# A grouped graph layer as a straight program over ten half-group items

**Trace summary.** How to read it: one execution, slowest core, us unless ns; L and a number is a source line. 1 busy time by engine, 2 the same in 40 slices (tenths; PEclk the granted TensorE clock), 3 DMA queues, 4 the chain that set the end, 5 groups by cost and what they waited for, 6 DMA issues and landing times. The chain is left out here.

```text
span 3297.4 us, 59314 instructions
## 1 busy us (share of the span) xinstructions
PE 2527.4 (77%) x17102; PEld 2145.4 (65%) x17102; DVE 1969.8 (60%) x7147; ACT 1352.5 (41%) x3993; POOL 882.2 (27%) x880
## 2 busy tenths in 40 slices
PE   5863999156579479999999759993762998958877
PEld 4653999145579467777777649992551774447777
DVE  6675355343645868888888743543577982256523
ACT  3422777111169442222222226662652662224433
POOL 0117755400073400000000176555432330032100
PEclk9976999677679789999999669996875999968799
DMA  4331444200424322233332223332110220000044
GB/s 129 122 124 69 136 120 118 80 0 0 110 90 114 93 80 101 102 120 120 123 136 75 65 75 115 110 106 69 49 30 17 96 102 30 0 16 0 0 128 131
DMA packets 249451, 271.82 MB, mean 82 GB/s; under 512 B 41332, under 2 KB 202100, under 8 KB 249204
## 3 DMA queue, kind: packets, MB, share of 16 engines
q1 hardware_dynamic: 227444, 222.67, 21.4%
q0 software_dynamic: 21760, 46.18, 4.6%
HBM read 183.81 MB, written 81.27 MB: 80 GB/s over the span
## 5 line engine op out<-in xcount | busy, mean ns | idle before, releaser
L644 ACT ACTIVATE top_hidden<-top_ps_up,top_b_up 128x128 f32<-128x128 f32 x960 | 274.9, 369 | 100.7 <-PE top_ps_up L573 94.7
L1512 PE MATMUL _scan_ps_reset_candidate<-x,ident 128*128 128x256 f32 (+1 forms) x822 | 260.8, 402 | 1.8 <-PEq L84 1.8
L573 PE MATMUL top_ps_up<-top_rows_t,top_w_up_here 128*128 128x128 f32 x1920 | 257.8, 278 | 0.8 <-ACT top_rows_t L627 0.6
L581 PE MATMUL top_ps_out<-top_w_down,top_hidden 128*128 x1920 | 253.5, 275 | 2.2 <-ACT top_hidden L644 1.4
L522 POOL DMA_INDIRECT top_rows_back<-sorted_out,top_slot x192 | 189.1, 985 | 205.3 <-DMA sorted_out<-top_out 123.0
L500 POOL IOTA top_expert_number_int<- 128x8 int32 x2 | 0.3, 138 | 902.0 <-POOLq L84 902.0
L573 PEld LDWEIGHTS top_ps_up<-top_rows_t,top_w_up_here 128*128 128x128 f32 x1920 | 237.0, 194 | 1.9 <-ACT top_rows_t L627 1.6
L581 PEld LDWEIGHTS top_ps_out<-top_w_down,top_hidden 128*128 128x128 f32 x1920 | 233.5, 192 | 2.9 <-issue 2.9
L813 DVE TENSOR_TENSOR top_out<-top_ps_out,top_b_down 128x128 f32<-128x128 f32 x240 | 69.5, 290 | 224.9 <-PE top_ps_out L581 223.7
L573 PE MATMUL glu_ps_up<-glu_rows_t,glu_w_up_here 128*128 128x128 f32 x1408 | 190.3, 278 | 5.3 <-DVE glu_hidden L803 2.8
L573 PEld LDWEIGHTS glu_ps_up<-glu_rows_t,glu_w_up_here 128*128 128x128 f32 x1408 | 172.3, 193 | 8.7 <-ACT glu_rows_t L627 4.8
(11 more groups left out here) (490 smaller groups left out, 6686.2 us busy)
## 6 DMA issues: line engine op xcount, KB each, us to landing
recur_adj_adj<-adj_band_scaled SPq DMA_DIRECT2D x32, 896.0 KB, 4.6
slice_weights<-make_sw SPq DMA_DIRECT2D x32, 512.0 KB, 2.6
spread_sw<-slice_weights SPq DMA_DIRECT2D x32, 512.0 KB, 3.6
recur_scan_push_adj<-in_push_adj SPq DMA_DIRECT2D x62, 256.0 KB
top_rows<-sorted_in SPq DMA_DIRECT2D x120, 128.0 KB
sorted_out<-top_out SPq DMA_DIRECT2D x120, 128.0 KB
recur_adj_adj<-in_far_adj SPq DMA_DIRECT2D x28, 512.0 KB, 4.0
sorted_in<-zeros SPq DMA_DIRECT2D x16, 720.0 KB
```

What stands on the lines that cost most here:

```text
L573: last = nc.tensor.matmul(ps_u[n % 2][:, c * P:(c + 1) * P], w_here[n % 2][:, c * P:(c + 1) * P], g_t[n % 2][:], start=True, stop=True)
L581: last = nc.tensor.matmul(ps_o[n % 2][:, 0:D], hid[n % 3][:, c * P:(c + 1) * P], wd[:, bass.ds(expert[n] * (HC * D) + c * D, D)], start=c ...
L644: last = nc.scalar.activation(hid[n % 3][:, c * P:(c + 1) * P], ps_u[n % 2][:, c * P:(c + 1) * P], ACT.Relu, bias=bu[:, bass.ds(expert[n] ...
L1512: return nc.tensor.matmul(out, lhs, rhs, start=start, stop=stop, skip_group_check=True)
```

**Starting point.**

| what | value |
|---|---|
| time, median of 3 runs | 3301.26 us (3299.83 to 3301.75) |
| the profiled execution's own time | 3299.04 us |
| its span in the profile | 3297.4 us |
| granted TensorE clock over the span | 0.866 |
| busy in 641 to 856 us: TensorE / VectorE / ScalarE | 111.74 / 89.11 / 25.80 us |
| granted clock in 641 to 856 us | 0.70 |
| the stage's first load is issued, its last instruction starts | 645.00, 853.96 us |
| last VectorE operation on an output half before the sum: clip and weight, 128x512 | 0.49 us each |
| a mask product on VectorE, 128x1024 | 1.23 us |
| a GpSimd product of the same size elsewhere (make_sw) | 1.90 us |

**Computes.**

```python
GROUPS = [list(range(25)), [0, 1, 2, 3, 4, 5, 6, 7, 8], [0, 9, 10, 11, 12, 13, 14], [6, 7, 8, 12, 13, 14], [3, 4, 5, 9, 10, 11]]

def _graph_conv(x, adj, W, b):
    A = adj + jnp.eye(n, dtype=adj.dtype)
    deg = jnp.sum(A, axis=-1)
    deg_safe = jnp.where(deg == 0, 1.0, deg)
    dinv = jnp.where(deg == 0, 0.0, deg_safe ** (-0.5))
    norm_adj = dinv[:, :, None] * A * dinv[:, None, :]
    support = jnp.einsum('bnd,de->bne', x, W)
    out = jnp.einsum('bnm,bme->bne', norm_adj, support) + b
    return jax.nn.relu(out)
norm_w = jax.nn.softmax(fusion_w)
fused = jnp.zeros_like(x)
for g, idx_list in enumerate(GROUPS):
    x_g, adj_g = x[:, idx, :], adj[:, idx][:, :, idx]
    h = _graph_conv(x_g, adj_g, W1[g], b1[g])       # 128 -> 256
    out_g = _graph_conv(h, adj_g, W2[g], b2[g])     # 256 -> 128
    fused = fused.at[:, idx, :].add(norm_w[g] * out_g)
```

**Patch.** The loop over groups becomes a straight program over ten items (group, half). In one slot TensorE does the hidden product of item s+1, the spread of hidden of item s, the spread of item s+2 and the out product of item s-1. Masked adjacency, scaled y and the spread's PSUM tile have two buffers each. The mask products are done by GpSimd. The degrees of all groups come from one round of products with the row mask, and the inverse roots from one round of small operations. The fusion weight is multiplied into the scale and bias ahead of the items, and the positive part is taken in the same instruction that adds into the sum. The loads have semaphores of their own and another order; y is normalised while they arrive. The final addition into x goes by halves. The positive part and scale of the hidden rows stay on VectorE, as before. Lines that the change removes stand in the kernel above and are mostly left out here.

```diff
     HALF = PACKS // 2
+    ITEMS = 2 * G
...
-        a_g = st.sb("group_adj_t", [P, PACKS, P])
+        a_g = [st.sb(f"group_adj_t{j}", [P, PACKS, P]) for j in range(2)]
...
+        deg = st.sb("degree", [P, PACKS, G])
+        empty = st.sb("empty", [P, PACKS, G])
+        dinv = st.sb("dinv", [P, PACKS, G])
+        dinv_fuse = st.sb("dinv_fusion", [P, PACKS, G])
...
-        ys = st.sb("y_scaled", [P, PACKS, D])
+        ys = [st.sb(f"y_scaled{j}", [P, PACKS, D]) for j in range(2)]
...
-        ps_u = st.ps("ps_spread", [P, 512])
+        ps_u = [st.ps(f"ps_spread{j}", [P, 512]) for j in range(2)]
...
             @block.gpsimd
             def _(pool):
                 nc.gpsimd.memset(a_t[:], 0.0).then_inc(cleared, 1)
+                pool.wait_ge(masks_here, 16)
+                pool.wait_ge(full, 1)
+                for g in range(G):
+                    if g >= 2:
+                        pool.wait_ge(v_ps, 2 * g - 2)
+                    nc.gpsimd.tensor_tensor(a_g[g % 2][:], a_t[:], masks[:, g:g + 1, :].to_broadcast([P, PACKS, P]), ALU.mult).then_inc(a_ready, 1)
 
             @block.sync
             def _(sp):
                 def row(a, n):
                     return a.rearrange("(a n) -> a n", a=1).to_broadcast([P, n])
+                sp.dma_start(fuse[:], row(fusion_w, G)).then_inc(fuse_here, 16)
+                sp.dma_start(rows[:], row_mask).then_inc(rows_here, 16)
+                sp.wait_ge(cleared, 1)
                 for q in range(SHARING):
                     src = adj_t.rearrange("(k q) m n -> q m k n", q=SHARING)[q, 0:JOINTS, :, 0:JOINTS]
+                    sp.dma_start(a_t[q * QUAD:q * QUAD + JOINTS, :, q * QUAD:q * QUAD + JOINTS], src).then_inc(adj_here, 16)
+                sp.dma_start(masks[:], pair_mask.rearrange("g p n -> p g n")).then_inc(masks_here, 16)
+                sp.dma_start(w1_sb[:].rearrange("p (g f) -> p g f", g=G), w1.rearrange("g d f -> d g f")).then_inc(in_here, 16)
+                sp.dma_start(b1_sb[:], row(b1.rearrange("g f -> (g f)"), G * HID)).then_inc(in_here, 16)
+                sp.dma_start(w2_sb[:].rearrange("p (g c f) -> p g c f", g=G, c=HC), w2.rearrange("g (c p) f -> p g c f", p=P)).then_inc(out_here, 16)
+                sp.dma_start(b2_sb[:].rearrange("p g f -> p (g f)"), row(b2.rearrange("g f -> (g f)"), G * D)).then_inc(out_here, 16)
 
             @block.tensor
             def _(pe):
                 mm = nc.tensor.matmul
+
+                def spread(n):
+                    g, h = divmod(n, 2)
+                    if h == 0:
+                        pe.wait_ge(a_ready, g + 1)
+                        pe.wait_ge(ys_ready, g + 1)
+                    if n >= 2:
+                        pe.wait_ge(u_ready, n - 1)
+                    for k in range(HALF):
+                        last = mm(ps_u[n % 2][:, k * P:(k + 1) * P], ys[g % 2][:, h * HALF + k, :], a_g[g % 2][:, h * HALF + k, :], start=True, stop=True)
+                    last.then_inc(u_ps, 1)
+
+                def hidden(n):
+                    g = n // 2
+                    if n == 0:
+                        pe.wait_ge(in_here, 32)
+                    else:
+                        pe.wait_ge(h_sum, n)
+                    pe.wait_ge(u_ready, n + 1)
+                    for k in range(HALF):
+                        last = mm(ps_h[k // 2][:, k % 2 * HID:(k % 2 + 1) * HID], u_t[n % 2][:, k * P:(k + 1) * P],
+                                  w1_sb[:, g * HID:(g + 1) * HID], start=True, stop=True)
+                    last.then_inc(h_ps, 1)
+
+                def spread_hidden(n):
+                    g, h = divmod(n, 2)
+                    if n >= 1:
+                        pe.wait_ge(v_ready, n)
+                    pe.wait_ge(h_ready, n + 1)
+                    for k in range(HALF):
+                        for c in range(HC):
+                            last = mm(ps_v[k // 2][:, (k % 2 * HC + c) * P:(k % 2 * HC + c + 1) * P],
+                                      hid[n % 2][:, k, c * P:(c + 1) * P], a_g[g % 2][:, h * HALF + k, :], start=True, stop=True)
+                    last.then_inc(v_ps, 1)
+
+                def outward(n):
+                    g = n // 2
+                    if n == 0:
+                        pe.wait_ge(out_here, 32)
+                    else:
+                        pe.wait_ge(o_taken, n)
+                    pe.wait_ge(v_ready, n + 1)
+                    for k in range(HALF):
+                        for c in range(HC):
+                            last = mm(ps_o[:, k * D:(k + 1) * D], v_t[n % 2][:, (k * HC + c) * P:(k * HC + c + 1) * P],
+                                      w2_sb[:, (g * HC + c) * D:(g * HC + c + 1) * D], start=c == 0, stop=c == HC - 1)
+                    last.then_inc(o_ps, 1)
+
+                pe.wait_ge(rows_here, 16)
+                pe.wait_ge(full, 1)
+                for k in range(PACKS):
+                    last = mm(ps_d[:, k * G:(k + 1) * G], a_t[:, k, :], rows[:], start=True, stop=True)
+                last.then_inc(deg_ps, 1)
+                for s in range(-2, ITEMS + 1):
+                    if 0 <= s + 1 < ITEMS:
+                        hidden(s + 1)
+                    if 0 <= s < ITEMS:
+                        spread_hidden(s)
...
+                    if 0 <= s + 2 < ITEMS:
+                        spread(s + 2)
+                    if 0 <= s - 1 < ITEMS:
+                        outward(s - 1)
...
             @block.scalar
             def _(act):
                 act.wait_ge(fuse_in, 1)
                 nc.scalar.activation(fuse[:], fuse[:], ACT.Exp).then_inc(fuse_out, 1)
+                act.wait_ge(deg_ready, 1)
+                nc.scalar.activation(deg[:], deg[:], ACT.Sqrt).then_inc(root_ready, 1)
+                for s in range(-2, ITEMS):
+                    if 0 <= s + 2 < ITEMS:
+                        act.wait_ge(u_ps, s + 3)
+                        nc.scalar.copy(u_t[s % 2][:], ps_u[s % 2][:]).then_inc(u_ready, 1)
+                    if 0 <= s < ITEMS:
+                        act.wait_ge(v_ps, s + 1)
                         for j in range(2):
+                            last = nc.scalar.copy(v_t[s % 2][:, j * 512:(j + 1) * 512], ps_v[j][:])
                         last.then_inc(v_ready, 1)
 
             @block.vector
             def _(dve):
                 v = nc.vector
+                mine = Own(dve, own, 0, 0)
+
+                def normalise(q):
+                    at = slice(q * HALVES, TILES, SHARING * HALVES)
+                    mine.step(v.tensor_tensor(quad0[:], core.x[0:QUAD, at, :],
+                                              core.mean[0:QUAD, at].unsqueeze(2).to_broadcast([QUAD, PACKS, D]), ALU.subtract))
+                    mine.step(v.tensor_tensor(y[q * QUAD:(q + 1) * QUAD, :, :], quad0[:],
+                                              core.rstd[0:QUAD, at].unsqueeze(2).to_broadcast([QUAD, PACKS, D]), ALU.mult))
+
+                def scale_y(g):
+                    if g >= 2:
+                        dve.wait_ge(u_ps, 2 * g - 2)
+                    v.tensor_tensor(ys[g % 2][:], y[:], dinv[:, :, g:g + 1].to_broadcast([P, PACKS, D]), ALU.mult).then_inc(ys_ready, 1)
+
+                def hidden(n):
+                    g, h = divmod(n, 2)
+                    if n == 0:
+                        dve.wait_ge(in_here, 32)
+                    if n >= 2:
+                        dve.wait_ge(v_ps, n - 1)
+                    dve.wait_ge(h_ps, n + 1)
+                    for k in range(HALF):
+                        last = v.scalar_tensor_tensor(hid[n % 2][:, k, :], ps_h[k // 2][:, k % 2 * HID:(k % 2 + 1) * HID],
+                                                      dinv[:, h * HALF + k, g:g + 1], b1_sb[:, g * HID:(g + 1) * HID], ALU.mult, ALU.add)
+                    last.then_inc(h_sum, 1)
+                    dve.wait_ge(h_sum, n + 1)
+                    for k in range(HALF):
+                        last = v.tensor_scalar(hid[n % 2][:, k, :], hid[n % 2][:, k, :], 0.0, dinv[:, h * HALF + k, g:g + 1], ALU.max, ALU.mult)
+                    last.then_inc(h_ready, 1)
+
+                def outward(n):
+                    g, h = divmod(n, 2)
+                    dve.wait_ge(o_ps, n + 1)
+                    for k in range(HALF):
+                        last = v.scalar_tensor_tensor(out[:, k, :], ps_o[:, k * D:(k + 1) * D], dinv_fuse[:, h * HALF + k, g:g + 1],
+                                                      b2_sb[:, g, :], ALU.mult, ALU.add)
+                    last.then_inc(o_taken, 1)
+                    dve.wait_ge(o_taken, n + 1)
+                    part = fused[:, h * HALF:(h + 1) * HALF, :]
+                    if g == 0:
+                        mine.step(v.tensor_scalar(part, out[:], 0.0, None, ALU.max))
+                    else:
+                        mine.step(v.scalar_tensor_tensor(part, out[:], 0.0, part, ALU.max, ALU.add))
+
+                normalise(0)
+                normalise(1)
+                dve.wait_ge(fuse_here, 16)
```

(117 more changed lines are left out.)

10 lines of the change are left out of this document (removed).

**After the run.** The kernel now needs 3.3% less time.

The changed kernel takes 3191.37 us (3188.01 to 3191.93, 3 runs) against 3301.26 us: a ratio of 0.9665, 95% interval 0.9643 to 0.9687. The profiled execution took 3188.01 us, its span is 3186.4 us.

The account below looks back on a forecast made before the run. No engine bounded the stage before; afterwards its busiest, TensorE, should. First spread 19, filling 10, ten items 72 and draining 5 make 106 us for a stage of 210, about 104 less: 3197 us, between 3184 and 3217.

Parts of the forecast that it names:

- The stage lies whole on the path: Stage at about 645 to 855 us, with barriers on both sides: a shorter stage comes off the total one for one.
- The first spread starts 13 us earlier: Before the groups: split loads and normalising in front put the first spread product at about 664 us instead of 677.
- Ten items go by the busiest engine: In the groups: four items under way let TensorE set the pace, about 7.2 us an item instead of 17.8.
- A busy TensorE is granted the full clock: In the groups: the four products' 9.7 us an item at a clock near 0.74 become about 7.2.
- The case held against it: In the groups: the clock stays where it is, items take 9.7 us and the time is about 3222 us.
- VectorE keeps about 5.4 an item: In the groups: VectorE's 14.0 us a group, less mask product, degree steps and one pass per output, halved.
- 19 us to the first spread, 10 to fill, 72 for ten items and 5 to drain: Whole stage: these terms make 106 us for a stage of 210, about 104 less; draining includes adding the last half.
- four rounds of their products go: In the groups: degrees for all groups at once remove four rounds of degree products; no size given.
- Serialised slots or late code: In the slots: engines waited for in turn, late run-once code, 20 us or more an item, about 3325 us; slower 0.02.

**Why the prediction was right, and where it was not.**

The kernel took 3191.4 us, 109.9 less than before. **The main cause is that masks, degrees and inverse roots no longer stand between the groups**, and that the full clock comes with it. With the changed kernel's items taken in the old order, group by group and step by step, the stage took 119.6 us of its old 210.2; with masks and degrees then put back between the groups as well, 175.9. The second step is 56.3 us, of which 54.8 lie from the first spread product to the end (154.4 for 99.6). By the rows about 34 of these are the four turns between groups, 8.3 to 8.6 us each, and about 21 are the same products at a lower granted clock (0.78 for 0.95).

The time from the first spread product to the stage's end fell by 98.8 us. Undone step by step, it splits so:

- 6.8 us for the loops written out (178.1 to 171.3, measured in the kernel before);
- 16.9 us (171.3 to 154.4) between that kernel and the changed one in the old order with masks and degrees back. No run takes this apart. Two waits in the traces account for over half of it: VectorE gives the hidden product's PSUM tile free after the scale and bias and no longer after the clip, so that the waits in front of that product fell from 15.1 to 9.3 us, and the spread's second PSUM tile took away 3.4 us. The shorter output steps are in the rest. The final sum by halves is worth little: from the end of the last out product to the stage's end it is 9.8 us for 10.3;
- 54.8 us for masks and degrees (154.4 to 99.6);
- 20.3 us for the interleaving of four items (99.6 to 79.3).

The order of undoing matters. No run keeps the interleaving and puts only masks and degrees back, so how much of the 54.8 us the interleaving would have hidden is open. How much the clock alone is worth was measured in the kernel before with its loops written out: idle products in TensorE's waits gave back 26.5 us (171.3 to 144.8, the granted clock from 0.75 to 0.96). Another 12.2 us come ahead of the first spread.

Point by point:

- *The stage lies whole on the path, so its time comes off one for one.* Right: stage and span both lost 111.0 us in the profiles, and the rest stayed at 3087.2 us.
- *The first spread starts 13 us earlier, by split loads and early normalising.* Right: 32.1 us after the stage's start became 19.9, 12.2 less.
- *Ten items go by the busiest engine, TensorE, at 7.2 us each, which is 97.0 us of product rows scaled by the clock of 0.74.* The engine was right (37.10 of 37.10 us busy), the term was too large: an item takes 6.2 us. The scaling itself came out, as the same rows are 71.5 us now. What it missed is that these rows overlap when products follow each other: 1.89 + 1.95 + 1.06 + 1.95 = 6.85 us of rows stand in a slot of 6.20. The other 3 us of the 71.5 lie at the start, where the first spread and the first hidden product took 2.05 and 3.58 us for 1.06 and 1.89.
- *A busy TensorE is granted the full clock.* Right: 1.00 in the full slots. The case held against it, 9.7 us an item and 3222 us, did not come. "TensorE: Matmul & The Clock Gate" of the Trainium skill ("What's actually happening") has the engine throttled by default to 1.2 GHz and released to 2.4 GHz by activity; the run with idle products agrees, 0.75 to 0.96.
- *VectorE keeps about 5.4 us an item, since GpSimd takes the mask product.* Wrong: 35.03 of 37.10 us, or 5.9 an item, within 6% of being the bound. Each GpSimd product of 2.4 us held up VectorE's clip and scale beside it, 3.1 to 3.3 us for 1.14. It did not show in the time, as TensorE never waited: with the mask products on VectorE instead, VectorE was busy 62.84 us for 65.58 and the time from the first spread to the end was the same 79.3 us.
- *19 us to the first spread, 10 to fill, 72 for ten items and 5 to drain make a stage of 106 us.* It came to 99.2: 19.9 to the first spread, 62 for ten items at 6.2, and 17.3 for filling and draining. The too large 72 was in part made good by the other two.
- *The interleaving was given the credit.* The prediction did say that a new group starts only when VectorE has finished the last one, but it gave that no price of its own, and of the degrees it said only that four rounds of their products go. It spoke of four items under way as what lets the stage go by its busiest engine. In the old order of the items the stage reached 119.6 us of 210.2, at the full clock in its middle, with waits of 1.85, 1.31 and 1.22 us a group. The forecast time came close, but of the gain only 20.3 us are the interleaving, once masks and degrees are out of the way.
- *Serialised slots or late code could make it slower, 3325 us.* Neither came: no slot serialised, and written out, the old loops ran 7.0 us shorter in the stage, not longer.

**What to carry to other kernels.**

Before building a deep interleave, look at the turn between two rounds of a loop: small dependent steps there (a mask, a row sum, a root) are cheap in busy time but hold every engine, and where their inputs are known ahead they can be done once for all rounds. Here that gave 54.8 us in the old order of the items, and the interleave on top of it 20.3. A TensorE wait is paid a second time where the half clock follows it: price the products at the full clock and the waits separately, and try idle products in the waits as a quick test of how much is clock. When the bound is the busiest engine, take its busy time without double counting, as rows of products that follow each other overlap. Moving an operation to GpSimd does not by itself relieve VectorE: here VectorE was less busy doing the product itself, and the time was the same.

**What the runs showed of the hardware.**

- A GpSimd product of two SBUF operands held up VectorE's in-place clip and scale. From the timeline of the kernel after: the first two of four that started at 692.38 took 2.81 us, where four take 1.14, next to a GpSimd product from 692.42 to 694.78. A tiny one met the same at the stage's start: 0.88 us for a 128x40 comparison beside the second mask product, 0.18 with no GpSimd product running. The "SBUF — State Buffer" page of the Trainium skill ("Who interferes with whom") has VectorE and GpSimd share one port pair as an exclusive lock that a `tensor_scalar` in a two-port mode needs; the held-up rows agree, though no row shows the port. Another form was not held up: with the items in the old order VectorE's scale and bias of an output, read from PSUM, ran for its first 0.6 us beside such a product (701.08 to 701.69) and took its usual 1.13 us for four.
- That product took GpSimd 2.34 to 2.50 us here; a GpSimd product of the same size in another stage takes 1.90 us. The two repeat their second operand along different dimensions (the packs here, the innermost one there); whether that makes the difference was not tried.
- The degree products, with one column each, took 3.58 us for 16 rows at the half clock and 1.95 us with the idle products, the same as 16 rows with 128 columns: they take as long as the weight loads beside them (3.49 us of rows at the half clock).
- A turn of a hardware loop cost VectorE 0.6 us between two instructions that depend on each other, and 0.04 us once it was written out.
- The same code outside the stage took between 3083.0 and 3096.4 us in eight profiles. On a kernel of 3.2 ms a local change of under 10 us has to be read from its stage.
